# Splitting the value weights and value latents into two float32r parts in an attention and mixture-of-experts kernel on eight cores

## The chip, the cores and the metric

The kernel runs on one Trainium2 chip, on all 8 of its cores. They do not talk to each other: cores 2b and 2b + 1 share batch element b, each owns 128 of its 256 tokens, and each reads the whole of the weights for itself. The metric is the device time in microseconds of the slowest core; the time given for a kernel is the median of its runs.

## What is computed

Two layers, each with a layer norm in front and behind and a residual. The first is grouped-query attention whose keys and values come out of small latents; the second is a mixture of 16 experts (the best 2 of each token) plus a shared expert. The part that the change touches is the values:

```python
q = (hidden_states @ Wq.T)                      # 32 heads of 128
kc = (hidden_states @ Wk_down.T)                # 8 groups, 32 latents each
vc = (hidden_states @ Wv_down.T)
lat = concatenate([kc, vc], axis=-1)            # per group, then reshaped
k_cmp, v_cmp = split(lat, 2, axis=-1)
k = (k_cmp @ Wk_up.T)                           # 8 heads of 128
v = (v_cmp @ Wv_up.T)
attn = softmax(where(causal, q @ k.T * scale, -1e9))
out = (attn @ v) @ Wo.T
x = x + layernorm(out)
x = x + layernorm(moe(layernorm(x)) + shared(layernorm(x)))
```

## The kernel before

**Two kinds of product.** A product in float32r takes one pass over its columns but keeps fewer bits of its operands. For most weights the kernel therefore splits each operand in a high part (float32r) and a low part (what is left) and multiplies three times: high by high, high by low, low by high. ScalarE writes the high part of a weight piece (`cut`, cut_hi, L829), VectorE subtracts it from the raw weights to get the low part (`cut`, cut_lo, L591). The helper `three` (L306 to L308) makes the three products in a row, `three_each` (L313, L314, L317) holds the ones with the low left part back to the end. Two weight chunks are not split, `WHOLE = ("k", "v")`: the up projections of keys and values are multiplied in plain float32 (`keys`, L388; `values`, L413), with the latents `lat` as they are.

**Loads.** Every chunk of weights is 128 partitions by 2048 float32 (the "dn" ones half). SyncE issues them in the order of `STREAM`; `weight_stream` writes that order. A chunk that is split goes to the next of 6 raw slots (`RAW_SLOTS`), and SyncE waits, before it issues, until the chunk 6 positions ahead in the ring has been split (`cut_done`). The split parts go to 5 slots (`CUT_SLOTS`), each free again when TensorE has used it up (`used_up`). The whole chunks have tensors of their own, w_k_raw and w_v_raw, and wait for nothing. The latents' and the first queries' chunks are split in 4 pieces of 512 columns, all others in 2 pieces of 1024.

**Order on the engines.** Each engine's list is written out by hand, and each engine works its list in order. Ahead of the attention loop: TensorE makes the latents, queries(0), keys(0), turns the queries, keys(1), scores(0), keys(2) and (3), queries(1), values(0) and (1), and turns queries(1). values(n) makes token half n % 2 and column half n // 2 of the values, in bank psO (n = 0) or psW. ScalarE and VectorE copy results out of PSUM (q_sb, k_t, q_turned by ScalarE; values' high part by ScalarE, `v_high`, their low part by VectorE, `v_low`), do the softmax (row_max and normalise_probs on VectorE, exponentials on ScalarE), and between these split the coming weights. `cut(n)` in their lists means: the next n pieces of the stream, whichever they are; so another order of the stream changes which chunk a `cut` splits.

**The loop.** There are 8 turns, one for each group of 4 heads. A turn i of TensorE's list is turn_probs(i), late_keys (turns 0 and 1 only), half of a projection (from turn 2), scores(i + 1), attend(i), queries(i + 2), values(i + 2) (turns 0 and 1 only), the other half of the projection (from turn 2), turn_queries(i + 2). project(0), in turn 2, waits until all low parts of the values are there, as it writes to psW too. Behind the loop come the last projection, the norms, the router and the ten pairs of expert products.

**Names in rows.** psQ takes the queries, psX the turned ones, psS the scores, psT keys and turned probabilities, psW values, projection and router. L829 is the body of the helper `copy` on ScalarE, L616 that of `low` on VectorE, L646 `row_max`, L658 `normalise_probs`, L369 `turn_queries`, L439 to L441 `turn_probs`, L425 and L426 `scores`.

Of the kernel before, what the change touches and what calls it, by code (L numbers as in the profile page):

```python
# [22 lines left out]
P = 128  # L23
# [4 lines left out]
B, S, HID = 4, 256, 512  # L28
# [4 lines left out]
UPC = 2  # L33
# [7 lines left out]
QUARTER = 512  # L41
# [7 lines left out]
def weight_stream():  # L49

    stream = [("lat", 0), ("q", 0), ("k", 0), ("q", 1), ("v", 0)]
    for i in range(NG):
        stream += [("o", j) for j in PROJECTED[i][0] + PROJECTED[i][1]]
        if i + 2 < NG:
            stream.append(("q", i + 2))
    stream += [("o", NG - 1), ("gu", 0)]
    for u in range(PAIRS):
        if u + 1 < PAIRS:
            stream.append(("gu", u + 1))
        if u >= 1:  # L60
            stream.append(("dn", u - 1))
    stream.append(("dn", PAIRS - 1))
    return list(dict.fromkeys(stream))
# [19 lines left out]
WHOLE = ("k", "v")  # L83
# [19 lines left out]
def build_program(nc, x, mask_in, w_q, w_lat, w_k, w_v, w_o, w_gate, w_gu, w_dn, out):  # L103
    dram = {"q": w_q, "o": w_o, "gu": w_gu, "dn": w_dn, "lat": w_lat, "k": w_k, "v": w_v}

    with ExitStack() as top:
# [75 lines left out]
        v_hi, v_lo = cut_pair("v", [P, KT, NG * D])  # L182
        w_whole = {what: sb(f"w_{what}_raw", [P, 4 * QUARTER]) for what in WHOLE}
        free()
# [24 lines left out]
        lat_mm, lat_even_done, lat_odd_done = sem("lat_mm"), sem("lat_even_done"), sem("lat_odd_done")  # L209
        k_mm, k_done = sem("k_mm"), sem("k_done")  # L210
# [22 lines left out]
        def used_up(c):  # L233

            what, i = STREAM[c]
            return {"q": (q_mm, i + 1), "lat": (lat_mm, 4), "o": (w_mm, i + 1),
                    "gu": (gu_mm, i + 1), "dn": (d_mm, i + 1)}[what]
# [66 lines left out]
        def _(pe):  # L304
# [100 lines left out]
            def values(n):  # L405

                t, half = n % 2, n // 2
                if n >= 2:

                    pe.wait_ge(v_lo_done, n)  # L410
                for c in range(UPC):
                    at = c * NG * D + half * QUARTER
                    mm = nc.tensor.matmul(bank_v[n], lat[:, 1, c, t * P:(t + 1) * P],  # L413
                                          whole("v", slice(at, at + QUARTER)), start=c == 0, stop=c == UPC - 1)
                mm.then_inc(v_mm, 1)
# [72 lines left out]
            early_keys(3)  # L488
            queries(1)
            values(0)  # L490
# [3 lines left out]
            for i in range(NG):  # L494
                before, behind = PROJECTED[i]
                turn_probs(i)
                if i < 2:
                    late_keys(2 * i + 4)
                for g in before:
                    project(g, (0, 1))  # L500
                if i + 1 < NG:
                    scores(i + 1)
                attend(i)
                if i + 2 < NG:
                    queries(i + 2)
                if i < 2:
                    values(i + 2)
                for g in behind:
                    project(g, (2, 3) if g in before else range(HPG))
                if i + 2 < NG:  # L510
                    turn_queries(i + 2)
# [71 lines left out]
        def _(dve):  # L583
# [45 lines left out]

            def v_low(n):  # L630
                at = slice(n // 2 * QUARTER, (n // 2 + 1) * QUARTER)
                low(v_hi_done, n + 1, v_lo[:, n % 2, at], bank_v[n], v_hi[:, n % 2, at], v_lo_done)
# [50 lines left out]
            cut(2)  # L683
# [3 lines left out]
            cut(1)  # L687
            v_low(0)
            cut(1)
            v_low(1)  # L690

# [133 lines left out]
        def _(act):  # L825
# [21 lines left out]

            def even_latents(j):
# [55 lines left out]
            even_latents(3)  # L904
            q_out(0)
            k_out(0)
            q_turn_out(0)
            k_out(1)
            cut(2)
            k_out(2)  # L910
            k_out(3)
            exponentials(0)
            q_out(1)
            cut(1)
            v_high(0)
            cut(1)
            v_high(1)
# [130 lines left out]
```

## Time and profile before

| | us |
|---|---|
| median of 3 runs | 163.16 |
| the 3 runs | 162.7, 163.16, 163.69 |
| the profiled execution, by its own time | 163.2 |
| its span, core 4 (the slowest) | 160.3 |
| spans of all cores | 159.0 to 160.3 |
| TensorE busy | 152.0 (95%) |
| VectorE busy | 135.0 (84%) |
| ScalarE busy | 114.5 (71%) |

The span goes from the first to the last instruction of a core; the other 2.9 us of the time lie around it. In the rows below PE is TensorE, PEld its weight loads, DVE VectorE, ACT ScalarE and SP SyncE. A row of a timeline gives the start, the time the instructions took, the engine and line, what is written and from what, their count, and in brackets the idle time in front with the work that ended it. TensorE's instructions overlap, so what one costs is the distance from its start to the next start, and not the time in its row. A float32 matmul of 512 columns is two records there.

### The profile page before, as it was taken

How to read it: one execution, taken by the hardware profiler on the slowest of the kernel's cores; microseconds unless marked ns; L12 is line 12 of the kernel's file. 1: busy time of each engine (PE TensorE's matmuls, PEld its weight loads, DVE VectorE, ACT ScalarE, POOL GpSimd, SP SyncE). 2: the span in 40 equal slices, each digit the busy share in tenths (PEclk: the TensorE clock that was granted, in tenths of full speed). 3: DMA queues.
4: the chain of work that ended last, by engine and by line, in shares of the span. 5: the costliest groups of instructions: out<-in, count | busy, mean ns of one | idle time of the engine just before them, and what ended most of it. 6: DMA issues, size and time to landing. Idle time of an engine off the chain costs nothing.

```text
span 160.3 us, 2465 instructions; the slowest of 8 cores (159.0 to 160.3 us)
## 1 busy us (share of the span) xinstructions
PE 152.0 (95%) x820; PEld 127.0 (79%) x820; DVE 135.0 (84%) x319; ACT 114.5 (71%) x211; POOL 3.6 (2%) x12
## 2 busy tenths in 40 slices
PE   6899999999999999999999999999999999999980
PEld 6689888498776688888888888796777888888870
DVE  1758809499699799989999899999599999999944
ACT  3157564989697989888897988973555887778600
POOL 1300000000000000000000000011000000000001
PEclk9999999999999999999999999999999999999999
DMA  5799999999966747776777465567308499994001
GB/s 149 208 323 335 319 357 353 329 352 331 360 208 241 260 137 237 251 243 219 235 253 262 133 204 192 163 229 262 135 0 259 150 317 294 317 321 180 0 0 65
DMA packets 6491, 36.81 MB, mean 230 GB/s; under 512 B 848, under 2 KB 1232, under 8 KB 2768
## 3 DMA queue, kind: packets, MB, share of 16 engines
q1 hardware_dynamic: 6336, 36.54, 68.4%
q10 hardware_dynamic: 144, 0.13, 0.2%
q8 instruction: 6, 0.10, 0.2%
q14 instruction: 5, 0.04, 0.1%
HBM read 36.41 MB, written 0.26 MB: 229 GB/s over the span
## 4 chain that ended last, share of the span: by engine, by line
PE 70%; DVE 15%; DMA 6%; ACT 4%; issue 3%; SPq 0%; DVEq 0%; ACTq 0%
DVE cut_lo L591 9%; PE psQ L314 6%; PE psQ L317 6%; PE psQ L313 6%; DMA raw<-w_lat 6%; PE psS L313 5%; PE psS L317 5%; PE psS L314 5%; PE psS L426 4%; PE psW L413 3%; ACT cut_hi L829 3%; PE psS L425 2%; PE psW L313 2%; PE psT L388 2%; PE psW L314 2%
## 5 line engine op out<-in xcount | busy, mean ns | idle before, releaser
L591 DVE TENSOR_TENSOR cut_lo<-raw,cut_hi 128x1024 fp32r<-128x1024 f32 (+1 forms) x68 | 76.2, 1156 | 8.5 <-ACT cut_hi L829 8.4
L829 ACT ACTIVATE cut_hi<-raw 128x1024 fp32r<-128x1024 f32 (+1 forms) x68 | 65.1, 1005 | 3.0 <-DMA raw<-w_lat 1.3
L883 ACT ACTIVATE probs<-probs,nmax 128x128 f32<-128x128 f32 (+1 forms) x32 | 14.2, 445 | 4.8 <-DVE nmax L650 4.7
L313 PE MATMUL psS<-cut_hi,xT_hi 128*128 128x512 f32 x40 | 16.1, 402 | 0.1
L314 PE MATMUL psS<-cut_lo,xT_hi 128*128 128x512 f32 x40 | 15.8, 395 | 0.0
L317 PE MATMUL psS<-cut_hi,xT_lo 128*128 128x512 f32 x40 | 15.5, 396 | 0.0
L313 PE MATMUL psW<-cut_hi,o_hi 128*128 128x512 f32 x32 | 13.2, 411 | 0.4 <-issue 0.4
L313 PE MATMUL psQ<-cut_hi,xT_hi 128*128 128x512 f32 x32 | 12.8, 400 | 0.0
L314 PE MATMUL psQ<-cut_lo,xT_hi 128*128 128x512 f32 x32 | 12.6, 394 | 0.0
L314 PE MATMUL psW<-cut_lo,o_hi 128*128 128x512 f32 x32 | 12.6, 394 | 0.0
L317 PE MATMUL psQ<-cut_hi,xT_lo 128*128 128x512 f32 x32 | 12.6, 394 | 0.0
L334 PE MATMUL psX<-ident 128*128 128x128 f32 x60 | 10.3, 346 | 1.6 <-POOL ident L291 1.6
L829 ACT ACTIVATE hid_hi<-psT 128x256 fp32r<-128x256 f32 x10 | 3.8, 384 | 10.8 <-PE psT L551 10.8
L334 PEld LDWEIGHTS psX<-ident 128*128 128x128 f32 x60 | 10.0, 259 | 1.7 <-POOL ident L291 1.6
L317 PE MATMUL psW<-cut_hi,o_lo 128*128 128x512 f32 x32 | 9.7, 393 | 0.0
L646 DVE CUSTOM_DVE_ANT_0 probs<-psS,mask 128x128 f32<-128x128 f32 (+1 forms) x32 | 9.6, 352 | 0.0
L426 PE MATMUL psS<-k_t,q_turned 128*128 128x256 f32 x32 | 9.6, 380 | 0.0
L317 PEld LDWEIGHTS psS<-cut_hi,xT_lo 128*128 128x128 f32 x40 | 7.4, 188 | 1.9 <-DVE xT_lo L616 0.2
L313 PEld LDWEIGHTS psS<-cut_hi,xT_hi 128*128 128x128 f32 x40 | 7.5, 188 | 1.7 <-ACT xT_hi L829 0.3
L314 PEld LDWEIGHTS psS<-cut_lo,xT_hi 128*128 128x128 f32 x40 | 7.5, 188 | 1.4
L658 DVE TENSOR_SCALAR probs<-probs,rinv 128x128 f32<-128x128 f32 (+1 forms) x32 | 8.1, 315 | 0.3
L616 DVE TENSOR_TENSOR pT_lo<-psT,pT_hi 128x768 fp32r<-128x768 f32 x8 | 7.6, 949 | 0.0
(155 smaller groups left out, 309.3 us busy)
## 6 DMA issues: line engine op xcount, KB each, us to landing
raw<-w_gu SPq DMA_DIRECT2D x10, 1024.0 KB, 6.3
raw<-w_q SPq DMA_DIRECT2D x8, 1024.0 KB, 16.4
raw<-w_o SPq DMA_DIRECT2D x8, 1024.0 KB, 6.7
raw<-w_dn SPq DMA_DIRECT2D x10, 512.0 KB, 6.1
raw<-w_lat SPq DMA_DIRECT2D x1, 1024.0 KB, 8.9
w_k_raw<-w_k SPq DMA_DIRECT2D x1, 1024.0 KB, 13.8
w_v_raw<-w_v SPq DMA_DIRECT2D x1, 1024.0 KB, 18.4
x_own<-x SPq DMA_DIRECT2D x1, 256.0 KB, 3.2
```

Source lines behind the costliest of these rows:

```text
L313: nc.tensor.matmul(dst, hi_l, hi_r, start=start and n == 0, stop=False)
L314: nc.tensor.matmul(dst, hi_l, lo_r, start=False, stop=False)
L317: mm = nc.tensor.matmul(dst, lo_l, hi_r, start=False, stop=stop and n == len(pairs) - 1)
L334: nc.tensor.matmul(psX[:, 0:P], ident[:], ident[:], start=True, stop=True)
L413: mm = nc.tensor.matmul(bank_v[n], lat[:, 1, c, t * P:(t + 1) * P], whole("v", slice(at, at + QUARTER)), start=c == 0, stop=c == UPC - 1)
L426: nc.tensor.matmul(psS[:, pair, LATE], q_turned[:, 1, heads, :], k_t[:, g, :], start=True, stop=True).then_inc(score_mm, 1)
L591: nc.vector.tensor_tensor(cut_piece(cut_lo, c, q), raw_piece(c, q), fp(cut_piece(cut_hi, c, q)), ALU.subtract).then_inc(cut_done, 1)
L616: nc.vector.tensor_tensor(dst, src, fp(hi), ALU.subtract).then_inc(done, by)
L646: nc.vector.tensor_tensor_reduce(out=probs[:, pair, cols], in0=psS[:, pair, cols], in1=mask[:, cols], scale=float(D) ** -0.5, scalar=-3e38 ...
L658: nc.vector.tensor_scalar(p, p, rinv[:, i:i + 1], None, ALU.mult).then_inc(prob_done, 1)
L829: return nc.scalar.activation(dst, src, ACT.Copy)
L883: nc.scalar.activation(p, p, ACT.Exp, bias=nmax[:, i:i + 1], accum_out=rsum[:, i:i + 1]).then_inc(exp_done, 1)
```

## The change

- "v" is no longer a whole chunk. It goes through the rings as the others do, in two pieces, so ScalarE and VectorE each get two more pieces of 1024 columns; w_v_raw is gone.
- In the stream "v" changes places with the second queries' chunk ("q", 1).
- The value half of the latents, `lat[:, 1]` (128 by 512), is split too: `lat_v_high` on ScalarE behind the last latents, `lat_v_low` on VectorE behind x_own.
- values(n) makes its two products of 512 columns with `three`, six float32r matmuls for what were two float32 ones.
- On TensorE values(0) stands ahead of queries(1), and values(3) behind turn_probs(1) and ahead of late_keys(6), where it stood behind queries(3). The cut slot of "v" is wanted again by q4, whose split therefore waits for values(3).
- ScalarE's and VectorE's lists are written anew up to the loop.

```diff
-    stream = [("lat", 0), ("q", 0), ("k", 0), ("q", 1), ("v", 0)]
+    stream = [("lat", 0), ("q", 0), ("k", 0), ("v", 0), ("q", 1)]
-WHOLE = ("k", "v")
+WHOLE = ("k",)
...
+        lat_v_hi, lat_v_lo = cut_pair("lat_v", [P, UPC, S])
...
-            return {"q": (q_mm, i + 1), "lat": (lat_mm, 4), "o": (w_mm, i + 1),
+            return {"q": (q_mm, i + 1), "lat": (lat_mm, 4), "v": (v_mm, 4), "o": (w_mm, i + 1),
...
+                pe.wait_ge(lat_v_lo_done, 1)
                 for c in range(UPC):
                     at = c * NG * D + half * QUARTER
-                    mm = nc.tensor.matmul(bank_v[n], lat[:, 1, c, t * P:(t + 1) * P],
-                                          whole("v", slice(at, at + QUARTER)), start=c == 0, stop=c == UPC - 1)
+                    hi, lo = weights(AT["v", 0], slice(at, at + QUARTER))
+                    own = slice(t * P, (t + 1) * P)
+                    mm = three(bank_v[n], lat_v_hi[:, c, own], lat_v_lo[:, c, own], hi, lo, c == 0, c == UPC - 1)
...
+            values(0)
             queries(1)
-            values(0)
             values(1)
...
                 turn_probs(i)
+                if i == 1:
+                    values(3)
                 if i < 2:
                     late_keys(2 * i + 4)
...
-                if i < 2:
-                    values(i + 2)
+                if i == 0:
+                    values(2)
...
+            def lat_v_low():
+                low(lat_v_hi_done, 1, lat_v_lo[:], lat[:, 1], lat_v_hi[:], lat_v_lo_done)
...
+            lat_v_low()
+            cut(4)
-            cut(2)
             dve.wait_ge(mask_landed, 16)
             row_max(0)
             normalise_probs(0)
-            cut(1)
             v_low(0)
             cut(1)
             v_low(1)
+            cut(1)
...
+            def lat_v_high():
+                act.wait_ge(lat_even_done, 8)
+                act.wait_ge(lat_odd_done, 8)
+                copy(lat_v_hi[:], lat[:, 1]).then_inc(lat_v_hi_done, 1)
```

ScalarE, from behind k_out(0) to q_out(1), before:

```order
L829 ACTIVATE q_turned<-psX 128x512
L829 ACTIVATE k_t<-psT 128x256
L829 ACTIVATE cut_hi<-raw 128x1024 x2
L829 ACTIVATE k_t<-psT 128x256 x2
L883 ACTIVATE probs,rsum<-probs,nmax 128x128
L883 ACTIVATE probs,rsum<-probs,nmax 128x256
L883 ACTIVATE probs,rsum<-probs,nmax 128x128
L883 ACTIVATE probs,rsum<-probs,nmax 128x256
L829 ACTIVATE q_sb<-psQ 128x512
```

And in the changed kernel, the same place:

```order
L839 ACTIVATE cut_hi<-raw 128x1024
L839 ACTIVATE q_turned<-psX 128x512
L839 ACTIVATE k_t<-psT 128x256
L839 ACTIVATE cut_hi<-raw 128x1024
L839 ACTIVATE k_t<-psT 128x256 x2
L839 ACTIVATE cut_hi<-raw 128x1024 x2
L898 ACTIVATE probs,rsum<-probs,nmax 128x128
L898 ACTIVATE probs,rsum<-probs,nmax 128x256
L898 ACTIVATE probs,rsum<-probs,nmax 128x128
L898 ACTIVATE probs,rsum<-probs,nmax 128x256
L839 ACTIVATE v_hi<-psO 128x512
L839 ACTIVATE q_sb<-psQ 128x512
```

The first piece of "v" now stands ahead of q_turned, its second piece behind the next k_t, and the two pieces of ("q", 1) have moved behind the last k_t, right ahead of the exponentials. The first high part of the values stands ahead of q_sb, where it stood behind it and a piece.

VectorE, from the last latents to row_max(0), before:

```order
L627 COPY lat<-psO 64x2x2x32 x2
L627 COPY lat<-psW 64x2x2x32 x2
L681 TENSOR_SCALAR x_own<-x_own,mean_var 128x512
L591 TENSOR_TENSOR cut_lo<-raw,cut_hi 128x1024 x2
L643 MEMSET waiter 128x1
L646 ISA probs,smax<-psS,mask 128x128
```

And changed:

```order
L633 COPY lat<-psO 64x2x2x32 x2
L633 COPY lat<-psW 64x2x2x32 x2
L690 TENSOR_SCALAR x_own<-x_own,mean_var 128x512
L622 TENSOR_TENSOR lat_v_lo<-lat,lat_v_hi 128x512
L597 TENSOR_TENSOR cut_lo<-raw,cut_hi 128x1024 x4
L652 MEMSET waiter 128x1
L655 ISA probs,smax<-psS,mask 128x128
```

The latents' low part is new, and four pieces ("v", "v", q1, q1) instead of two (q1, q1) stand ahead of row_max.

TensorE in turn 1 of the loop, from the end of turn_probs(1) to scores(2), before:

```order
L441 MATMUL psT<-ident,probs 128x128
L388 MATMUL psQ<-lat,w_k_raw 128x256 x4
L425 MATMUL psS<-k_t,q_turned 128x128
L426 MATMUL psS<-k_t,q_turned 128x256
L425 MATMUL psS<-k_t,q_turned 128x128
L426 MATMUL psS<-k_t,q_turned 128x256
```

And changed:

```order
L445 MATMUL psT<-ident,probs 128x128
L308 MATMUL psW<-cut_hi,lat_v_hi 128x512
L309 MATMUL psW<-cut_lo,lat_v_hi 128x512
L310 MATMUL psW<-cut_hi,lat_v_lo 128x512
L308 MATMUL psW<-cut_hi,lat_v_hi 128x512
L309 MATMUL psW<-cut_lo,lat_v_hi 128x512
L310 MATMUL psW<-cut_hi,lat_v_lo 128x512
L390 MATMUL psQ<-lat,w_k_raw 128x256 x4
L429 MATMUL psS<-k_t,q_turned 128x128
L430 MATMUL psS<-k_t,q_turned 128x256
```

values(3) has moved in between turn_probs and late_keys as six matmuls. Where it stood, between queries(3) and turn_queries(3), nothing is left.

## Rows read from the trace of the kernel before

**Rows 1.** Page, part 4: shares of the span in the chain that ended last.

```profile
PE 70%; DVE 15%; DMA 6%; ACT 4%; issue 3%; SPq 0%; DVEq 0%; ACTq 0%
```

**Rows 2.** Busy time by stretch: PE, PEld, DVE, ACT, POOL, then PEclk, DMA share, GB/s.

```profile
20.50:32.50 12.00, 12.00 (x53) 8.60 (x52) 5.97 (x19) 8.96 (x20) 0.00 (x0) 1.00 1.01 349
42.20:52.50 10.30, 10.05 (x51) 7.72 (x50) 9.17 (x23) 9.10 (x19) 0.00 (x0) 1.00 0.71 249
62.50:71.50 9.00, 9.00 (x50) 7.66 (x49) 8.47 (x23) 7.91 (x17) 0.00 (x0) 1.00 0.79 249
154.00:160.00 6.00, 1.69 (x15) 1.48 (x13) 2.82 (x8) 0.00 (x0) 0.55 (x1) 1.00 0.12 44
```

**Rows 3.** Timeline of PE before the loop: start us, us, instruction, idle before.

```profile
22.74 0.47 PE L425 MATMUL psS<-k_t,q_turned 128*128 128x128 f32 x2
...
25.68 0.59 PE L313 MATMUL psQ<-cut_hi,xT_hi 128*128 128x512 f32 x1
26.10 0.40 PE L314 MATMUL psQ<-cut_lo,xT_hi 128*128 128x512 f32 x1
...
28.67 1.88 PE L413 MATMUL psO<-w_v_raw,lat 128*128 128x512 f32 x4
...
32.10 0.60 PE L369 MATMUL psX<-ident,q_sb 128*128 128x128 f32 x4
32.53 0.27 PE L439 MATMUL psT<-ident,probs 128*128 128x128 f32 x1
```

**Rows 4.** Timeline of ACT, the same stretch.

```profile
22.07 0.60 ACT L829 ACTIVATE q_turned<-psX 128x512 f32<-128x512 f32 x1
...
23.22 1.99 ACT L829 ACTIVATE cut_hi<-raw 128x1024 fp32r<-128x1024 f32 x2
...
26.06 0.39 ACT L829 ACTIVATE k_t<-psT 128x256 f32<-128x256 f32 x1 [0.48 <-PE psT L388]
28.14 0.40 ACT L883 ACTIVATE probs<-probs,nmax 128x128 f32<-128x128 f32 x1 [1.69 <-DVE nmax L650]
...
29.91 0.57 ACT L829 ACTIVATE q_sb<-psQ 128x512 f32<-128x512 f32 x1
...
33.24 0.58 ACT L829 ACTIVATE q_turned<-psX 128x512 f32<-128x512 f32 x1
```

**Rows 5.** Timeline of DVE, the same stretch.

```profile
19.36 0.49 DVE L681 TENSOR_SCALAR x_own<-x_own,mean_var 128x512 f32<-128x512 f32 x1
24.30 2.36 DVE L591 TENSOR_TENSOR cut_lo<-raw,cut_hi 128x1024 fp32r<-128x1024 f32 x2 [4.45 <-ACT cut_hi L829]
...
26.70 0.29 DVE L646 CUSTOM_DVE_ANT_0 probs<-psS,mask 128x128 f32<-128x128 f32 x1
...
30.26 1.01 DVE L658 TENSOR_SCALAR probs<-probs,rinv 128x128 f32<-128x128 f32 x4
...
34.95 0.94 DVE L616 TENSOR_TENSOR pT_lo<-psT,pT_hi 128x768 fp32r<-128x768 f32 x1
```

**Rows 6.** Timeline of SP (first row), DMA issues with us to landing (the others).

```profile
3.54 1.65 SPq L271 DMA_DIRECT2D raw<-w_q  x1
...
raw<-w_q SPq DMA_DIRECT2D x1, 1024.0 KB, 17.1
...
w_v_raw<-w_v SPq DMA_DIRECT2D x1, 1024.0 KB, 18.4
```

**Rows 7.** Timelines of turns 0 and 1: PE (three rows), DVE, ACT.

```profile
42.87 1.89 PE L388 MATMUL psQ<-lat,w_k_raw 128*128 128x256 f32 x8
45.01 0.49 PE L425 MATMUL psS<-k_t,q_turned 128*128 128x128 f32 x2 [0.24 <-ACT q_turned L829]
...
53.61 0.47 PE L313 MATMUL psW<-cut_hi,o_hi 128*128 128x512 f32 x1 [0.37 <-issue]
...
42.61 0.69 DVE L616 TENSOR_TENSOR v_lo<-psW,v_hi 128x512 fp32r<-128x512 f32 x1 [1.33 <-ACT v_hi L829]
...
50.53 0.60 ACT L829 ACTIVATE q_sb<-psQ 128x512 f32<-128x512 f32 x1
```

More of the change, by code:

```diff
@@ L209, in build_program @@
         lat_mm, lat_even_done, lat_odd_done = sem("lat_mm"), sem("lat_even_done"), sem("lat_odd_done")
+        lat_v_hi_done, lat_v_lo_done = sem("lat_v_hi_done"), sem("lat_v_lo_done")
         k_mm, k_done = sem("k_mm"), sem("k_done")
@@ L904, in _ @@
             even_latents(3)
+            lat_v_high()
             q_out(0)
             k_out(0)
+            cut(1)
             q_turn_out(0)
             k_out(1)
-            cut(2)
+            cut(1)
             k_out(2)
             k_out(3)
+            cut(2)
             exponentials(0)
+            v_high(0)
             q_out(1)
             cut(1)
-            v_high(0)
+            v_high(1)
             cut(1)
-            v_high(1)
             q_turn_out(1)
```

## The prediction

> **What bounds the kernel now.** I read the chain that ended last first [rows 1]: 70% of the span is TensorE, so the reader should expect a microsecond taken from or added to TensorE's queue to show in the end. The busy time by stage says where that holds [rows 2]: from 20.5 to 32.5 us TensorE is busy for all 12.00 us while VectorE works only 5.97; in a steady turn of the attention loop (62.5 to 71.5) TensorE is busy for 9.00 of 9.00 and VectorE for 8.47. So before the loop VectorE has room and in the loop nearly none. Then I read the three queues around the change instruction by instruction [rows 3 to 5], the landing of the two weight chunks that change places [rows 6], and the four places in turns 0 and 1 of the loop that the moved values touch [rows 7]. In these rows the reader is to see who starts when, since each engine works its list in order: one piece of work put in front of a needed one delays all behind it.
>
> **Values on TensorE.** values(0) and values(1) start at 28.67 and the next work at 32.10 [rows 3]: 3.43 us for two, 1.715 each. The new form is six matmuls of 512 columns in float32r. The rows give their pace: from 26.10 to 28.67 lie eleven of them, 0.234 each, so six take 1.40. Four values save 4 x (1.715 - 1.40) = 1.26 us. One more price: the first float32r matmul behind float32 ones takes 0.42 to the next instead of 0.234 (25.68 to 26.10). queries(1) pays that today, values(0) pays it tomorrow, so it moves and costs nothing; values(3), now behind transposes, may pay it anew. Bounds 0 to 0.19, and I take 0.08. This is the whole gain the change can bring.
>
> A rule speaks to its size. The Trainium skill (FP8 and Floating Point Precision, TensorE Precision Notes) counts a true float32 product as four passes through the array. By that count three passes would take 1.29 us instead of 1.715, and the gain would be 1.72 us. The rows say 1.26, and the forecast goes by them.
>
> **What is added.** Two pieces of values' weights on ScalarE, 1.99 us for two of that shape [rows 4], and on VectorE 2.36 us for two [rows 5]; the latents' high part on ScalarE, 0.57 (as q_sb, the same shape [rows 4]), and their low part on VectorE, 0.69 (as v_lo [rows 7]). The latents' parts hide: VectorE is idle from 19.85 to 24.30 [rows 5], and the next work that anyone waits for on ScalarE is k_out(0), right ahead of 22.07 [rows 4], so both are done by about 21, and values(0) needs them at 26.5. Without that cover they would cost 0.6 to 1.3. No DMA byte is added. The chunk "v" takes the place of q1 in SP's queue; q1 was issued at 3.54 and landed 17.1 later, at 20.6 [rows 6], and a chunk issued next landed 18.4 after its issue, around 23.5. ScalarE wants v at 21.95 and q1 at 27.3 (below), so neither is late, by 1.3 and 3.7 us.
>
> The ring of raw slots now holds v, so the first o chunk waits for the latents' pieces, q4 for q0's, and o1 for v's (about 26 instead of 18). Behind them on SP stand only later loads. o1 is wanted at 56; 18.4 us after 26, as a load in a full queue took [rows 6], is 44, in time. I price the loads at nothing; bounds 0 to 1.
>
> **The path before the loop.** I follow the queues with the durations of the rows.
> - ScalarE: q_turned(0) starts at 22.07, right behind k_out(0) [rows 4]. Now a v piece of 1.0 stands between: q_turned(0) starts at about 22.95 and ends at 23.55. scores(0) starts at 23.6 instead of 22.74 [rows 3]: **+0.85**.
> - values(0) comes at 25.68 + 0.85 = 26.5. The second v piece follows k_out(1) on ScalarE (23.8 to 24.8) and VectorE's half ends at 26.0, so it does not wait. It ends at 26.5 + 0.19 + 1.40 = 28.1.
> - queries(1) needs q1's pieces. They stand behind k_out(3), which ended at 26.45 and now ends at 27.3. ScalarE: 27.3 to 28.3 to 29.3; VectorE 28.3 to 29.45 to 30.6. queries(1) starts at 29.5: **+1.4** idle on TensorE. It and values(1) end at 29.5 + 2.8 + 1.4 = 33.7, where today 32.10 stands.
> - VectorE's row_max(0) stands behind all four pieces: 30.6 instead of 26.66, later by 3.95 [rows 5]. VectorE's idle 4.45 us ahead of its first q1 piece take the v pieces, but q1's themselves now come at 28.3 rather than 24.3, since ScalarE makes them after k_out(3). The exponentials start at 28.14 + 3.95 = 32.1, and q_out(1) 1.77 later (29.91 today), plus 0.5 for v_high(0), which is now ahead of it: 34.35, ending at 34.9. turn_queries(1) starts at 35.0 and not at 33.7: **+1.25** idle. turn_probs(0) follows at 35.4 (the probabilities are ready at 31.27 + 3.95 = 35.2) where it stood at 32.53. The shift is **+2.9**, with two savings of 0.315 already in it.
> - q_turned(1) ended at 33.82 and pT_low(0) began at 34.95 [rows 4, 5]; they move by about 3.9 and 3.8, to 37.7 and 38.7. scores(1) is due at 37.8 (six transposes, 0.65, and late_keys, 1.75 as in [rows 7], behind 35.4) and the low product of attend(0), which needs pT_low's 0.95, some 2 us later, so neither waits: the margin between TensorE and the two others is used up, not overdrawn.
>
> **The path in turns 0 and 1.** Turn 0 saves 0.315 in values(2): +2.55. Then values(3) stands behind turn_probs(1), where late_keys began at 42.87; TensorE gets there at 45.4. It waits for v_lo(2), which ran from 42.61 to 43.30 right behind v_hi(2) and now ends at 45.85 [rows 7]: +0.45 idle. values(3) takes 1.48, late_keys start at 47.3 (+4.45). The wait of scores(2) for q_turned (0.24, about 0.35 with the weights that load behind it) is gone: +4.1. q_sb(3) moves from 50.53 to 54.65 and ends at 55.25, and turn_queries(3) stands directly behind queries(3), with nothing between any more: about 0.85 bare. Ten transposes at 0.43 per four bring TensorE to 56.4. project(0) needs v_lo(3): q_sb, then v_hi (0.5), then v_lo (0.69) end at 56.45. It starts at 56.5 instead of 53.61 [rows 7]: **+2.9**. The 0.37 of idle that stood there is what the new gap ate.
>
> From there each turn is the same list on each engine, TensorE has no idle time to give back [rows 2], and the loads go by events that all move along. The sum: +0.85 + 1.4 + 1.25 + 0.45 + 0.85 + 0.08 of new waits, less 1.26 saved and less 0.7 of old waits (0.24 and 0.37, with the weight loads behind them), is +2.9. The profiled execution took 163.2 us by its own time, for a span of 160.3 on the slowest core; the 2.9 around the span stay. It is within 0.1 of the median, 163.16. Forecast: 163.2 + 2.9 = **166.1 us**.
>
> **Rivals.**
> - *The work fits into VectorE's gap.* The 3.05 us added are less than the 4.45 idle [rows 5], and if row_max(0) starts early enough to keep q_sb(1) ahead of TensorE, only the saving is left: 163.2 - 1.3 = 161.9, faster. It decides at q_out(1): it has to end by about 33.7, so row_max(0) has to start by 29.4, and queries(1) must not wait. Against it is the order on ScalarE: q1's pieces stand behind k_out(3). Chance 0.03.
> - *Part of the delay is bought back.* If ScalarE and VectorE run the short pieces closer than in my sum, or project(0) and turn_queries(3) wait less, the waits at queries(1) and in turn 1 shrink by half: +1.5, 164.7. For it: every wait here is a difference of two sums. Chance 0.13.
> - *VectorE keeps its whole delay.* Row_max(0) is 3.95 late, and in turn 1 VectorE works 9.17 of 10.30 us [rows 2]. If it can't make up the 1.0 between its shift and TensorE's, TensorE waits for pT_lo and probs: 163.2 + 3.9 = 167.1. Chance 0.13.
> - *TensorE's clock.* The granted clock is 1.00 in every stretch of [rows 2], even in the last 6 us, where TensorE works 1.69. My longest new gap is 1.4. If it fell to the lower level, 1.2 GHz, behind such gaps, the 2.8 us of queries(1) would double: 168.9. The Trainium skill (TensorE: Matmul & The Clock Gate, What's actually happening) has the clock fall to half after idleness; that row shows no fall. Chance 0.02.
> - *Nothing changes*, as the gains and waits cancel: 163.2. Chance 0.02.
>
> **How the numbers follow.** The forecast, 165.5 to 166.8, has 0.67; the rivals above take the rest. Reaching to 167.3 and 164.9, the range holds the forecast, VectorE's rival and a part of the bought-back one, some 0.85 before the doubt in the base (its three runs lie between 162.7 and 163.69), 0.8 with it. A comparison of this kernel can tell about 0.5%, 0.8 us, from no change. Faster by more than that: 0.03. Within it: the no-change case and the edge of the bought-back one, 0.04. Slower by more: 0.93.
>
> **What would show it.** In the changed kernel: scores(0) at 23.6 with an idle wait for q_turned; queries(1) with an idle of about 1.4 for cut_lo; row_max(0) at about 30.6; turn_queries(1) waiting for q_sb about 1.25; values(3) waiting for v_lo, turn_queries(3) for q_sb; values at 1.40 each; and from turn 2 on every turn again 9.0 us long. It is wrong if row_max(0) starts before 29.4, if ScalarE waits for the v chunk, or if the turns 2 to 5 change their length.

## The result and the profile after

The changed kernel takes 1.0206 times as long as the kernel before, with a 95% interval of 1.0151 to 1.0262: 163.2 us, the median of the kernel before beside it, times this ratio is 166.6 us. The median of the changed kernel's own executions is 166.4. A second set of runs gave 1.0193 (1.0146 to 1.024), about 166.3. In some executions part of the chip's cores runs at a lower granted clock for most of the span, with either kernel, and the ratios and medians here leave those out. The profiled execution took 166.39 us, with a slowest span of 163.6 on core 0.

The chain that ended last, as in [rows 1]:

```profile
PE 39%; DVE 31%; DMA 17%; ACT 7%; issue 3%; SPq 2%; DVEq 0%; ACTq 0%
```

This chain is that of core 0, and the landing of w_v is in it with 11% (its share by line on the page). On core 4 of the same execution the chain does not pass through that load:

```profile
PE 71%; DVE 18%; ACT 5%; DMA 2%; issue 2%; DVEq 0%; ACTq 0%
```

So the 39% of TensorE say that on core 0 ScalarE waited for the load, by little, and not that TensorE has stopped being the bound of the rest. Busy time by stretch, the columns as in [rows 2], the stretches moved along with the work:

```profile
20.50:35.50 15.00, 11.99 (x58) 9.17 (x57) 8.15 (x22) 9.66 (x21) 0.00 (x0) 1.00 1.00 329
45.00:55.50 10.50, 9.43 (x50) 7.62 (x47) 9.22 (x24) 8.89 (x19) 0.00 (x0) 1.00 0.57 208
65.80:74.80 9.00, 9.00 (x51) 7.67 (x50) 8.47 (x23) 7.89 (x17) 0.00 (x0) 1.00 0.67 229
```

Before the loop TensorE is busy for 11.99 us as before, but needs 15 for it. In the third stretch, a steady turn, nothing has changed: 9.00 of 9.00, and VectorE 8.47. So the loss has to lie before turn 2. TensorE there, answering to [rows 3], on core 0:

```profile
20.60 1.02 PE L390 MATMUL psT<-lat,w_k_raw 128*128 128x256 f32 x4
...
23.68 0.49 PE L429 MATMUL psS<-k_t,q_turned 128*128 128x128 f32 x2 [0.71 <-ACT q_turned L839]
...
26.63 0.58 PE L308 MATMUL psO<-cut_hi,lat_v_hi 128*128 128x512 f32 x1
...
29.76 0.47 PE L315 MATMUL psQ<-cut_hi,xT_hi 128*128 128x512 f32 x1 [1.38 <-DVE cut_lo L597]
...
32.63 0.39 PE L308 MATMUL psW<-cut_hi,lat_v_hi 128*128 128x512 f32 x1
...
35.11 0.66 PE L371 MATMUL psX<-ident,q_sb 128*128 128x128 f32 x4 [0.92 <-ACT q_sb L839]
35.60 0.27 PE L443 MATMUL psT<-ident,probs 128*128 128x128 f32 x1
```

The reader is to see three brackets that [rows 3] does not have: 0.71 us for q_turned, 1.38 for q1's cut_lo, 0.92 for q_sb. What made TensorE wait is on ScalarE, as in [rows 4], and on VectorE, as in [rows 5]:

```profile
22.09 1.06 ACT L839 ACTIVATE cut_hi<-raw 128x1024 fp32r<-128x1024 f32 x1
23.05 0.58 ACT L839 ACTIVATE q_turned<-psX 128x512 f32<-128x512 f32 x1
...
27.02 0.38 ACT L839 ACTIVATE k_t<-psT 128x256 f32<-128x256 f32 x1 [0.48 <-PE psT L390]
27.30 1.99 ACT L839 ACTIVATE cut_hi<-raw 128x1024 fp32r<-128x1024 f32 x2
32.23 0.40 ACT L898 ACTIVATE probs<-probs,nmax 128x128 f32<-128x128 f32 x1 [2.94 <-DVE nmax L659]
...
34.48 0.58 ACT L839 ACTIVATE q_sb<-psQ 128x512 f32<-128x512 f32 x1
```

```profile
20.42 0.69 DVE L622 TENSOR_TENSOR lat_v_lo<-lat,lat_v_hi 128x512 fp32r<-128x512 f32 x1 [0.24 <-ACT lat_v_hi L839]
...
28.39 2.36 DVE L597 TENSOR_TENSOR cut_lo<-raw,cut_hi 128x1024 fp32r<-128x1024 f32 x2 [2.28 <-ACT cut_hi L839]
...
30.78 0.29 DVE L655 CUSTOM_DVE_ANT_0 probs<-psS,mask 128x128 f32<-128x128 f32 x1
```

A piece of v (22.09) stands ahead of q_turned (23.05), and q1's two pieces (27.30) behind the last k_t (27.02). VectorE sits through the same: row_max(0) at 30.78 follows q1's low parts at 28.39, and the exponentials start at 32.23, 2.94 us idle having passed on ScalarE. The low part of the latents (20.42) hides, as it should. v's load, as in [rows 6], issue and us to landing:

```profile
3.62 1.33 SPq L273 DMA_DIRECT2D raw<-w_v  x1
...
raw<-w_v SPq DMA_DIRECT2D x1, 1024.0 KB, 18.4
```

It landed at 22.02, and ScalarE took it at 22.09, 0.43 us behind the start of the k_t in front. On core 1, where v had landed in time, the distance is 0.28. So ScalarE waited 0.15 us for v here; it waited on cores 2 and 5 too, and on those three cores scores(0) waits 0.71 to 0.85 us, on the other five 0.55 to 0.56. In turns 0 and 1, answering to [rows 7], TensorE, then VectorE, then ScalarE:

```profile
46.21 0.50 PE L308 MATMUL psW<-cut_hi,lat_v_hi 128*128 128x512 f32 x1 [0.32 <-DVE v_lo L622]
...
47.71 1.89 PE L390 MATMUL psQ<-lat,w_k_raw 128*128 128x256 f32 x8
...
55.49 0.66 PE L371 MATMUL psX<-ident,q_sb 128*128 128x128 f32 x4 [0.75 <-ACT q_sb L839]
...
56.75 0.47 PE L315 MATMUL psW<-cut_hi,o_hi 128*128 128x512 f32 x1
```

```profile
45.47 0.69 DVE L622 TENSOR_TENSOR v_lo<-psW,v_hi 128x512 fp32r<-128x512 f32 x1 [0.27 <-ACT v_hi L839]
```

```profile
54.84 0.60 ACT L839 ACTIVATE q_sb<-psQ 128x512 f32<-128x512 f32 x1 [0.42 <-PE psQ L319]
```

values(3) waits 0.32 for v_lo(2), and turn_queries(3) 0.75 for q_sb(3), as queries(3) and it now stand side by side.

Cores of one run, and runs, differ in when the first latents have been loaded and split (keys(0) starts between 19.16 and 20.53 in the kernel before), so starts in different runs can't be compared as they stand. I therefore compare distances on TensorE's timeline, as medians over the eight cores of a profiled run: from keys(0) (20.60 on core 0 above) to turn_probs(0) (35.60 there), on to turn_probs(2), on to the transposes of x1 behind the loop, and from keys(0) to the end of the span.

| us | keys(0) to turn_probs(0) | to turn_probs(2) | to x1 | keys(0) to end | lowest and highest of the first |
|---|---|---|---|---|---|
| before | 12.00 | 19.89 | 56.09 | 139.86 | 11.99 to 12.01 |
| changed | 14.85 | 20.37 | 55.71 | 142.99 | 14.84 to 15.15 |
| changed, second profile | 14.86 | 20.38 | 55.70 | 142.97 | 14.85 to 15.76 |

The loss is 3.1 us from keys(0) to the end: 2.85 before the loop, 0.5 in turns 0 and 1, and 0.4 of it is back in turn 2, where the 0.37 us in front of project(0) [rows 7] are gone. From there to the end the two kernels agree within 0.1. The steps add up to 2.95; the medians of the whole distance give 3.1, with the cores in them that had waited for v. The 3.4 us of the ratio have an interval of 2.5 to 4.3, so the 0.3 that are left need no cause of their own. keys(0) came at 19.58 in the median of the cores before, at 20.12 and 19.80 in the two profiles of the changed kernel.

### The profile page after: what moved, and what is told of

Read it like the earlier page. It is cut to its first block, busy times and chain, and to the rows that moved or that the text cites. A ratio compares the mean times of both kernels' runs of the same rounds, so it can differ in the third digit from the quotient of the medians.

```text
span 163.4 us, 2492 instructions; the slowest of 8 cores (162.8 to 163.6 us)
## 1 busy us (share of the span) xinstructions
PE 151.2 (93%) x828; PEld 127.9 (78%) x828; DVE 138.3 (85%) x322; ACT 116.6 (71%) x214; POOL 3.6 (2%) x12
## 4 chain that ended last, share of the span: by engine, by line
PE 39%; DVE 31%; DMA 17%; ACT 7%; issue 3%; SPq 2%; DVEq 0%; ACTq 0%
DVE cut_lo L597 19%; DMA raw<-w_v 11%; DMA raw<-w_gu 6%; PE psQ L319 4%; PE psQ L316 4%; PE psS L430 4%; PE psQ L315 4%; ACT cut_hi L839 3%; PE psS L429 2%; PE psW L315 2%; PE psQ L390 2%; PE psW L319 2%; PE psW L316 2%; DVE hid L784 2%; PE psX L371 2%
## 5 line engine op out<-in xcount | busy, mean ns | idle before, releaser
L597 DVE TENSOR_TENSOR cut_lo<-raw,cut_hi 128x1024 fp32r<-128x1024 f32 (+1 forms) x70 | 78.7, 1158 | 8.6 <-ACT cut_hi L839 8.5
L839 ACT ACTIVATE cut_hi<-raw 128x1024 fp32r<-128x1024 f32 (+1 forms) x70 | 67.1, 1006 | 3.4 <-DMA raw<-w_q 1.3
L315 PEld LDWEIGHTS psQ<-cut_hi,xT_hi 128*128 128x128 f32 x32 | 6.0, 188 | 3.1 <-issue 1.8
```

The lines of the kernel that those rows point to most:

```text
L315: nc.tensor.matmul(dst, hi_l, hi_r, start=start and n == 0, stop=False)
L597: nc.vector.tensor_tensor(cut_piece(cut_lo, c, q), raw_piece(c, q), fp(cut_piece(cut_hi, c, q)), ALU.subtract).then_inc(cut_done, 1)
L839: return nc.scalar.activation(dst, src, ACT.Copy)
```

## The experiments

The theory: the loss comes from where the pieces and the values stand in the lists, that is from four or five separate waits. The rival: it comes from the amount, 3.05 us more work on VectorE and 2.6 on ScalarE.

**row_max(0) ahead of q1's low parts**, one edit to the changed kernel:

```diff
             lat_v_low()
-            cut(4)
+            cut(2)
             dve.wait_ge(mask_landed, 16)
             row_max(0)
+            cut(2)
             normalise_probs(0)
```

> The changed kernel with one edit: on VectorE row_max(0) stands between v's two pieces and q1's two. Theory (the cost is the place of q1's pieces and what waits behind them, not the added work): row_max(0) starts near 27 and not 30.8, the exponentials near 29.4; queries(1) still waits for cut_lo (29.8), but the wait of turn_queries(1) for q_sb, 0.92 in the changed kernel, is gone and turn_probs(0) starts near 34.5 instead of 35.6. The time falls by about 1.1: near 165.5, 1.4% over the kernel before. Rival (the work added on VectorE, 3.05 us, is the cost): the same work is there, so the time stays near 166.6.

Measured: a ratio to the kernel before of 1.0088 (1.006 to 1.0115), median 164.5 us; keys(0) to turn_probs(0) 13.75 and keys(0) to the end 141.68, against 14.85 and 142.99. The edit gives 1.3 us of distance to the end, the theory's 1.1 and a little more. This profile has keys(0) at 19.44, earlier than the changed kernel's, which may be the rest of the 2 us between the two times. On ScalarE the timeline shows why:

```profile
28.56 0.39 ACT L899 ACTIVATE probs<-probs,nmax 128x128 f32<-128x128 f32 x1
...
30.32 0.58 ACT L840 ACTIVATE v_hi<-psO 128x512 fp32r<-128x512 f32 x1
32.25 0.60 ACT L840 ACTIVATE q_sb<-psQ 128x512 f32<-128x512 f32 x1 [1.36 <-PE psQ L319]
```

The exponentials (28.56) no longer wait for q1's low parts, v_hi (30.32) is out of the way early, and q_sb (32.25) waits 1.36 us for TensorE, where in the changed kernel TensorE waited for it. The added work is all there and more than a third of the loss is gone, so the amount alone is not the cost. The wait at queries(1) is still 1.38.

**q_turned(0) ahead of v's pieces**, one edit to the changed kernel:

```diff
             k_out(0)
-            cut(1)
             q_turn_out(0)
             k_out(1)
-            cut(1)
+            cut(2)
```

> The changed kernel with one edit: on ScalarE q_turned(0) and k_out(1) stand ahead of v's two pieces instead of between them. Theory: scores(0) starts near 22.8 and not 23.7 (no wait), keys(3) and k_out(3) come 0.9 earlier, and so do q1's pieces, row_max(0) and q_sb(1); values(0) now waits about 0.9 for v's second piece. queries(1) near 28.8, turn_probs(0) near 34.7. The time falls by about 0.9: 165.7. Rival (added work is the cost): 166.6, unchanged.

Measured: 1.0123 (1.0088 to 1.0158), median 165.2 us; keys(0) to turn_probs(0) 14.12, keys(0) to the end 142.08: 0.7 and 0.9 less than in the changed kernel. The expected 0.9 holds for the whole distance. Another part of what I expected does not: values(0) was to wait some 0.9 us for v's second piece, and its fourth matmul starts 0.40 us behind the third (26.13 to 26.53) where 0.234 is the pace. TensorE on core 4:

```profile
28.61 0.47 PE L315 MATMUL psQ<-cut_hi,xT_hi 128*128 128x512 f32 x1 [1.12 <-DVE cut_lo L597]
...
33.96 0.66 PE L371 MATMUL psX<-ident,q_sb 128*128 128x128 f32 x4 [0.92 <-ACT q_sb L839]
```

q1's wait is still there (1.12), and so is q_sb's (0.92); what went is the bracket at scores(0). The first distance is the same on all cores here (14.11 to 14.12), since no one needs v right as it lands.

**Values in one float32 product**, in the changed kernel (the low parts are made but not multiplied, so the values have only the high parts of their weights):

```diff
-                    mm = three(bank_v[n], lat_v_hi[:, c, own], lat_v_lo[:, c, own], hi, lo, c == 0, c == UPC - 1)
+                    mm = nc.tensor.matmul(bank_v[n], lat[:, 1, c, own], fp(hi), start=c == 0, stop=c == UPC - 1)
```

> The changed kernel, but TensorE multiplies each values product once in float32, as the kernel before did, from v's high part and the unsplit latents; the low parts are still made but enter no product. Each values takes 1.72 us instead of 1.40. Theory (TensorE's saving in values(0) and values(1) is swallowed by the waits at queries(1) and turn_queries(1), that of values(2) and values(3) counts): the waits at queries(1) and turn_queries(1) shrink by 0.3 each and turn_probs(0) starts where it did, 35.6; the time rises by 0.6, to 167.2. Rival (TensorE bounds all of it): up by 1.26, to 167.9. Second rival (TensorE's time does not count at all): 166.6.

Measured: 1.0201 (1.0166 to 1.0235), median 166.4 us, no different from the changed kernel by its time; the theory had 167.2. By distances it is: keys(0) to turn_probs(0) 14.91 (14.85), the next 21.01 (20.38), keys(0) to the end 143.60 (142.97). Both halves of the theory hold, 0.05 in values(0) and (1) and 0.63 in values(2) and (3). A comparison of times to 0.5% doesn't carry 0.6 us, and the earlier start, 19.54 against 19.80 and 20.12, may have hidden a part. TensorE on core 6:

```profile
29.23 0.47 PE L315 MATMUL psQ<-cut_hi,xT_hi 128*128 128x512 f32 x1 [1.05 <-DVE cut_lo L597]
...
34.58 0.66 PE L371 MATMUL psX<-ident,q_sb 128*128 128x128 f32 x4 [0.60 <-ACT q_sb L839]
...
45.98 1.98 PE L418 MATMUL psW<-cut_hi,lat 128*128 128x512 f32 x4 [0.32 <-DVE v_lo L622]
```

The waits at queries(1) and turn_queries(1) are 1.05 and 0.60 instead of 1.38 and 0.92, smaller by just the 0.32 that each product got longer. So half of what the three passes save on TensorE never reached the end of the kernel.

**The kernel before, with q1's pieces late**:

```diff
             k_out(1)
-            cut(2)
             k_out(2)
             k_out(3)
+            cut(2)
             exponentials(0)
```

> The kernel before with one edit and no added work: on ScalarE q1's two pieces stand behind k_out(2) and k_out(3), where the changed kernel has them. Theory (that place alone makes most of the loss): the high parts 26.4 to 28.4, queries(1) starts near 28.7 instead of 25.7 with a bare wait for cut_lo, row_max(0) near 29.8, turn_probs(0) near 35.4 instead of 32.5; the time is 163.2 + 2.8 = 166.0. Rival (the added work is the cost): 163.2, unchanged, as VectorE and ScalarE do no more than before.

Measured: 1.0285 (1.023 to 1.0339), 4.7 us over the kernel before and not 2.8. The rival falls again, as there is no added work at all. The theory's size holds on cores 4 and 7, where keys(0) to turn_probs(0) is 15.0; on the other six it is 16.3 to 17.87. Busy time by stretch on core 6 (columns as in [rows 2]):

```profile
26.00:28.00 2.00, 0.00 (x0) 0.00 (x0) 1.12 (x1) 1.79 (x2) 0.00 (x0) 0.91 0.99 359
28.00:30.00 2.00, 1.75 (x4) 1.49 (x5) 1.97 (x9) 0.00 (x0) 0.00 (x0) 0.50 1.04 336
30.00:32.00 2.00, 2.00 (x6) 1.52 (x6) 0.66 (x5) 1.27 (x6) 0.00 (x0) 0.50 1.00 315
32.00:34.00 2.00, 2.00 (x6) 1.46 (x5) 1.19 (x5) 0.78 (x4) 0.00 (x0) 0.50 0.96 295
```

TensorE had done nothing from 25.5 to 28.25, and the granted clock is 0.50, the lower level of 1.2 GHz, for six microseconds in which it works all the time:

```profile
28.25 0.76 PE L313 MATMUL psQ<-cut_hi,xT_hi 128*128 128x512 f32 x1 [2.77 <-DVE cut_lo L591]
28.82 0.63 PE L314 MATMUL psQ<-cut_lo,xT_hi 128*128 128x512 f32 x1
```

From 28.25 to 28.82 are 0.57 us, and 0.43 each from there, where [rows 3] has 0.234. That is the rival "TensorE's clock" of the prediction, which the changed kernel's gaps of up to 1.4 us did not bring about in its two profiles. One of its timed executions, 167.93 us, had two cores with a mean granted clock of 0.985 and 0.990 and 1.5 to 2 us more than the others. The mean does not say where the clock fell, and the kernel before has cores at 0.982 to 0.984 in some executions too.

There is a second place. The slowest core of this profile, core 2 with a span of 166.3, had its first split weights late: TensorE was idle for 1.97 us up to 12.04, its granted clock was 0.50 from 14 to 16, and keys(0) started at 22.09, 2 us behind the other cores. So the 4.7 us of the slowest core are not all made at queries(1).

The next runs look for what the two orders give together, and for an order that has the split at no cost.

**The changed kernel again**, as a control:

> The changed kernel once more, beside the others of this call. Both theories: 166.4 to 166.6. From keys(0) to the first turn_probs on TensorE 15.0 us in the median of the cores (12.0 in the kernel before).

Measured: 1.0193 (1.0146 to 1.024), median 166.0, and 14.86 in the first distance. One core, core 2, has 15.76. ScalarE and TensorE there:

```profile
21.51 1.06 ACT L839 ACTIVATE cut_hi<-raw 128x1024 fp32r<-128x1024 f32 x1 [0.81 <-DMA raw<-w_v]
...
23.11 0.49 PE L429 MATMUL psS<-k_t,q_turned 128*128 128x128 f32 x2 [1.42 <-ACT q_turned L839]
```

keys(0) came early on this core, at 19.26, and v landed late, 17.9 us after its issue where the other cores have 16.5 to 17.5: 0.81 us too late for ScalarE, and with q_turned behind it scores(0) waited 1.42 and not 0.56.

**Both edits of order** in the changed kernel (the two diffs above together):

> The changed kernel with both edits of order: on ScalarE q_turned(0) and k_out(1) ahead of v's pieces, on VectorE row_max(0) ahead of q1's pieces. All of the added work is still there. Theory (waits out of the order are the cost, and these two are separate ones): from keys(0) to turn_probs(0) 12.95 us, the waits of scores(0) and turn_queries(1) are gone and only that at queries(1), about 1.1, is left; the time is about 2.0 under the changed kernel's, 164.5, 0.8% over the kernel before. Rival (the two edits take away one and the same wait): no better than the better of them alone, 1.2 under the changed kernel: 165.3.

Measured: 1.0151 (1.0104 to 1.0198), median 165.05: no better than row_max(0) first by itself (1.0088). The first distance is 13.57 in the median and 15.1 on core 4, the slowest, and seven cores have spans of 160.5 to 161.5, core 4 163.0. TensorE on core 4, then VectorE there:

```profile
28.85 0.47 PE L315 MATMUL psQ<-cut_hi,xT_hi 128*128 128x512 f32 x1 [1.70 <-DVE cut_lo L597]
...
29.47 0.63 PE L319 MATMUL psQ<-cut_hi,xT_lo 128*128 128x512 f32 x1
29.89 0.63 PE L315 MATMUL psQ<-cut_hi,xT_hi 128*128 128x512 f32 x1
```

```profile
23.77 2.36 DVE L597 TENSOR_TENSOR cut_lo<-raw,cut_hi 128x1024 fp32r<-128x1024 f32 x2 [3.00 <-ACT cut_hi L840]
...
27.49 2.36 DVE L597 TENSOR_TENSOR cut_lo<-raw,cut_hi 128x1024 fp32r<-128x1024 f32 x2
```

VectorE makes v's pieces (23.77), then row_max(0), then q1's pieces (27.49), and has next to no idle time between them. ScalarE began the first high part of q1 at 25.81, and VectorE can follow 1.09 us behind such a start (27.30 and 28.39 in the changed kernel), so it came 0.6 us late. That is the difference between the 1.70 us that queries(1) waits and the 1.1 I expected: here the amount of work on VectorE has its share. The two edits take 1.3 us out of the first distance, where one alone takes 1.1 and the other 0.7 and I had 1.9 for both. The rival is near the truth: what the second edit gives goes for the most part into the longer wait at queries(1).

The clock comes on top. Two matmuls behind the gap the pace is 0.42 (29.47 to 29.89), the lower clock; in this profile it is so on this core alone. The timed executions have one to four cores each with a mean granted clock of 0.986 to 0.989 and spans some 1.5 us longer, which fits, though only the profiled one shows the place.

**The gap filled.** Two runs put matmuls of the identity, whose result nothing reads, in front of queries(1), in the kernel before with q1 late and in the changed kernel with both edits:

```diff
             early_keys(3)
+            keep_warm(20)
             queries(1)
```

```diff
             values(0)
+            keep_warm(12)
             queries(1)
```

> The kernel before with q1's pieces behind k_out(3), as in the earlier run, plus twenty matmuls of the identity on TensorE between keys(3) and queries(1), whose result nothing reads. They take some 2.3 of the 2.77 us in which TensorE stood idle there. Theory (behind the bare gap the granted clock fell to its lower level on five of eight cores, and that is what made the run 4.7 us slower than the kernel before instead of 2.9): with the gap filled the clock stays at 1.00 on all cores, all of them take 15.0 us from keys(0) to turn_probs(0), and the time is 166.0. Rival (the extra comes from a later split of the weights or a load on these cores): 167.9 again, and uneven from core to core.

> The changed kernel with both edits of order, plus twelve matmuls of the identity on TensorE between values(0) and queries(1), some 1.4 of the 1.7 us of idle time there. Theory (the clock fell on one or two cores of each run, and the slowest core sets the time): the clock stays up everywhere, every core takes 13.5 us from keys(0) to turn_probs(0), and the time is 0.8 under the one without them: 164.5. Rival: 165.3, unchanged.

Measured: the first 1.0224 (1.0193 to 1.0255) instead of 1.0285; the second 1.0101 (1.0074 to 1.0129) instead of 1.0151, median 164.6 instead of 165.05. In both pairs the intervals still overlap. I had put in too many: a float32 matmul is two records of 0.11 us, so twenty took 4.4 us and not 2.3, and twelve took 2.6 and not 1.4. TensorE and its stretches on core 4 of the first:

```profile
25.40 4.63 PE L334 MATMUL psX<-ident 128*128 128x128 f32 x40
29.79 0.48 PE L313 MATMUL psQ<-cut_hi,xT_hi 128*128 128x512 f32 x1
...
28.00:30.00 2.00, 2.00 (x20) 2.00 (x19) 1.97 (x9) 0.00 (x0) 0.00 (x0) 1.00 0.95 315
30.00:32.00 2.00, 2.00 (x11) 1.60 (x10) 0.75 (x8) 1.18 (x5) 0.00 (x0) 1.00 1.01 332
```

queries(1) starts 1.4 us later than the weights would have let it, and still the kernel is not slower than with the bare gap. The first distance is 16.46 to 16.47 on all eight cores, where it was 15.0 to 17.87, and 14.29 to 14.45 instead of 13.55 to 15.10 in the second. The median core gains nothing by the filler, 16.46 against 16.45, and loses 0.7 in the second, 14.31 against 13.57: what is gained is on the slowest core. With TensorE kept at work the granted clock stays at 1.00 behind queries(1) on all cores of both profiles, so it was the idle time that brought the lower clock; the number of matmuls that would be enough was not tried.

The profiled execution of the second took 167.0 us and is not in the ratio. Its cores 0 and 1 have spans of 165.0 and 164.8, and their loss lies ahead of keys(0), which starts at 22.86 and 22.63: TensorE was idle there for 2.75 and 2.70 us before the first product of the latents, and the granted clock fell to 0.50. From keys(0) on they run as the other cores do.

**The values by halves.** Here q1 comes ahead of v again, and the order on TensorE is that of the kernel before. The columns of v's weights are laid out by halves of the values, so values(0) and (1) need only the first piece. The pieces go where the engines were idle. Against the changed kernel, cut short:

```diff
-    stream = [("lat", 0), ("q", 0), ("k", 0), ("v", 0), ("q", 1)]
+    stream = [("lat", 0), ("q", 0), ("k", 0), ("q", 1), ("v", 0)]
...
-                    at = c * NG * D + half * QUARTER
+                    at = (2 * half + c) * QUARTER
...
+            queries(1)
             values(0)
-            queries(1)
...
-            cut(4)
+            cut(2)
             dve.wait_ge(mask_landed, 16)
             row_max(0)
+            cut(1)
             normalise_probs(0)
+            cut(1)
             v_low(0)
             cut(1)
             v_low(1)
-            cut(1)
...
                 o_low(i)
+                todo -= min(2, todo)
+                if i == 0:
+                    cut(1)
+                    todo -= 1
                 if i < 2:
                     v_low(i + 2)
-                cut(todo - min(2, todo))
+                cut(todo)
```

ScalarE has the same pieces at the matching places.

> The values split as in the changed kernel, with another order: q1's chunk comes ahead of v's again, values(0) and values(1) stand behind queries(1) and values(3) behind queries(3), as before the change. The columns of v's weights are laid out by halves of the values, so that values(0) and (1) need the first piece only. That piece is split in ScalarE's idle time ahead of the exponentials and in VectorE's behind row_max(0); the second takes the place of q2's first piece, q2's second that of q3's first, and one more piece goes in where both engines waited for values(2). Theory (the added work has room in idle stretches; TensorE saves 0.3 for each values where nothing waits): keys(0) to turn_probs(0) 12.0 with a wait of some 0.6 for v's cut_lo that eats what values(0) and (1) save; values(2) and (3) save 0.6; 162.5, 0.4% under the kernel before. Rival (work added on VectorE, 3.05 us, shows whatever its place): 163.2 + 1 to 3.

Measured: 0.9978 (0.9949 to 1.0006), the same as the kernel before within the measurement; keys(0) to the end 139.69 against 139.86. All of the added work is there and the kernel is no slower, so the rival's 1 to 3 us are not there. It is not free, though: TensorE's saving of 1.26 us, by the prediction's count, is in this kernel, and only 0.17 of it is left in the distance, where I had 0.7. TensorE on core 0:

```profile
27.95 0.47 PE L308 MATMUL psO<-cut_hi,lat_v_hi 128*128 128x512 f32 x1 [0.56 <-DVE cut_lo L595]
...
43.50 0.49 PE L429 MATMUL psS<-k_t,q_turned 128*128 128x128 f32 x2 [0.34 <-ACT q_turned L842]
...
51.90 0.47 PE L315 MATMUL psW<-cut_hi,o_hi 128*128 128x512 f32 x1 [0.37 <-issue]
```

values(0) waits 0.56 for v's cut_lo as expected; scores(2) waits 0.34 for q_turned, where it had 0.24, and in front of project(0) the 0.37 of [rows 7] are still there. By distance the part before the loop has become longer, 12.16 against 12.00, in spite of the 0.63 that values(0) and (1) save, and turns 0 and 1 are 0.42 shorter.

**q_turned ahead of the last piece**, on ScalarE in turns 0 and 1, and then **one piece of VectorE's later**:

```diff
-                cut(todo)
+                cut(todo - 1 if i < 2 else todo)
                 if i + 2 < NG:
                     q_turn_out(i + 2)
+                cut(1 if i < 2 else 0)
```

```diff
-                cut(min(2, todo))
+                now = min(3 if i == 1 else 2, todo)
+                cut(now)
...
-                cut(todo)
+                cut(todo - 1 if i == 0 else todo)
```

> As the one with v by halves, with one more edit: in turns 0 and 1 of the loop ScalarE makes q_turned ahead of its last weight piece, not behind it. Theory: scores(2) no longer waits for q_turned (0.24 before, about 0.5 with the earlier values), so up to 0.3 under the other: 162.3. Rival (VectorE's pT_low, behind the same pieces, is late next): equal to the other, 162.5.

> As the kernel with v by halves and q_turned ahead of the last weight piece, and on VectorE the last weight piece of turn 0 goes behind row_max(2), so that it no longer stands ahead of pT_low(1). Theory: the wait of attend(1) for pT_lo, 0.47, is gone, scores(2) does not wait either, and turns 0 and 1 are 0.4 shorter; 162.3, 0.4% under the kernel before. Rival (the probabilities of group 2 are late next, since three pieces stand ahead of them): 162.7, as the other two.

Measured: 0.9988 (0.9956 to 1.002) and 0.9999 (0.9979 to 1.0018), and from keys(0) to the end 139.79 and 139.86. Both rivals were right. TensorE on core 0 of the first, and of the second:

```profile
46.46 0.62 PE L465 MATMUL psO<-pT_lo,v_hi 128*128 128x512 f32 x2 [0.47 <-DVE pT_lo L620]
```

```profile
51.58 0.33 PE L443 MATMUL psT<-ident,probs 128*128 128x128 f32 x1 [0.61 <-DVE probs L665]
```

The wait of scores(2) is gone and one of 0.47 for pT_lo has come; with the piece moved that one is gone and one of 0.61 for the probabilities has come. Turns 0 and 1 have VectorE as a second bound right behind TensorE. No version here is clearly faster than the kernel before.

## Why the prediction was right, and where it was not

The forecast was 166.1 us, and the time is 166.6, inside the range. The order on the engines made the loss, as forecast. Point by point:

- **scores(0), +0.85**: 3.08 us behind keys(0) on core 0, where it was 2.21 on core 4 before: +0.87. But 0.15 of it is the wait for v, which I had excluded; on the five cores that did not wait it is +0.71 (20.03 to 22.95 on core 1). The cause is right, the agreement on core 0 is luck. The run with q_turned first took the wait away.
- **queries(1), +1.4**: an idle of 1.38 in the bracket, but my 1.4 was a distance, and that is 1.55 (28.21 to 29.76). It makes up for the 0.14 at scores(0). **row_max(0)** at 30.6: 30.78 on a core that ran 0.07 later and waited 0.15 for v. Right.
- **turn_queries(1), +1.25**: the bracket says 0.92, but the start moves by 1.08 (34.03 to 35.11), as the weights of the transposes load behind it. The sum to turn_probs(0), +2.9, is +2.85, though its parts are off by up to 0.17 either way.
- **Turns 0 and 1**: values(3) waits 0.32, I had 0.45; turn_queries(3) 0.75, I had 0.85. The change in distance is +0.5, and I had the same within 0.1.
- **The 0.37 in front of project(0) given back**: 0.38 in the distance from turn_probs(2) to x1. Right; from turn 2 on nothing changed.
- **The sum, +2.9**: the steps up to x1 add up to +2.95 (2.85 + 0.48 - 0.38), the medians of the whole distance to +3.1. Three of the eight cores had waited for v, 0.15 to 0.3, which lifts the second figure; the rest of the 0.2 is not explained. Two small errors cancel inside: the distance with values(2) fell by 0.22 and not 0.315 (9.47 from turn_probs(0) to turn_probs(1) against 9.69), and the waits in turn 1 were shorter than I had them. The other 0.3 of the 3.4 lies within the interval of the ratio.
- **"Neither is late"** was the step that failed. I gave v a margin of 1.3 us, from the 17.1 that q1's chunk took to land on one core [rows 6]. v took 18.4 on core 0 and ScalarE waited 0.15 for it there; three cores of this profile and three of the control waited, core 2 of the control for 0.81. That ScalarE waits for v was one of my own signs of being wrong. A core whose latents come early wants v early too, and v does not land earlier for it. It cost little, as only some cores pay: 0.15 to 0.9 in the first distance.
- **The saving of 1.26** is in the sum beside waits that it shortens. The run with float32 products shows what it is worth by itself: 0.05 before the loop and 0.63 in turns 0 and 1. So the saving reaches the end only by half.
- **The clock**, 0.02 as a rival, did not decide here, but the runs with gaps of 1.7 and 2.77 us show that it was near. The chance was too small, and the row of the last 6 us, on which it rested, was a poor witness: it shows the clock where hardly a matmul follows the gap.

## What to carry to other kernels

Three float32r products in place of one float32 product save time only where TensorE is not about to wait; before pricing a saving, look for the next event that TensorE needs and whether it moves too. In lists worked in order the place of a piece can cost more than the piece: 3 us of added work, with TensorE's saving of 1.26 against it, left the time as it was between the right instructions and cost 3 us between the wrong ones, and moving two pieces with no work added cost as much. Two edits that each take a wait away need not add, as the second can move the first wait to another engine. And a bare wait on TensorE costs more than its length if the clock falls behind it on one core of eight.

## What the runs showed of the hardware

- Behind a TensorE gap of 2.77 us the granted clock fell to its lower level on six of eight cores, for about 3 us on five and more than 6 on core 6 (0.43 us from one matmul of 512 columns to the next, 0.234 otherwise); behind one of 1.70 us on one of eight in the profile; behind one of 1.38 us on none in three profiles (the changed kernel twice, row_max(0) first). Ahead of the first product of the latents, idle times of 1.97, 1.99, 2.70 and 2.75 us on four cores of three profiles all had the lower clock around them, and one of 1.80 on core 0 of the changed kernel did not. Useless matmuls in the gap kept the clock at 1.00 behind it on all sixteen cores, and the ratio was 0.005 to 0.006 lower with them even where they overran the gap by 1.4 us, with intervals that overlap.
- A float32 product of 512 columns takes 0.86 us where three float32r passes take 0.70, a ratio of 0.82, where the rule that the prediction names would give 0.75.
- The load at v's place in the queue took 16.5 to 17.6 us to land on the eight cores before (q1's chunk), and 16.9 to 18.4 and 16.5 to 17.9 in the two profiles after (v's): the spread is as large as the margin that I had given it.
